# Wider idle products and a reordered first block in a fused adaptive-convolution and feed-forward kernel

## What was changed

- The tile of the idle products becomes 128 x 256, and each has 256 columns instead of 128. There are 9 instead of 20 at the start and 4 instead of 5 behind H1; the 2 behind the first half of LOGIT stay; the 4 ahead of the first fold and the 6 ahead of the mix go.
- The four folds of the second pair leave the middle of block 0's up product: two go behind the first four, two behind the second mix chunk. Their PSUM bank 7 must be free from the start, so chunks 2 and 3 of the first mix use banks 5 and 4 again, and chunk 3 waits for h_lo of chunk 1.
- VectorE makes block 0's `next_aggregate` ahead of the squares instead of after them.
- The bias rows are made in two halves by POOL and ScalarE; TensorE waits for both. ScalarE splits the first part of up_w first, then casts the bias rows, then copies the rows of the bias and att_P.
- VectorE copies weight_T after the reciprocal and att_tiles instead of ahead of them.

```diff
--- before.py
+++ after.py
@@ -64,7 +64,7 @@
     LAT_BANK = [0, 1]
     GATE_BANK = 2
     MIX_BANK = [3, 0, 2, 3]
-    MIX0_BANK = [5, 4, 7, 5]
+    MIX0_BANK = [5, 4, 5, 4]
     TOP_BANK = 1
 
     x_v = x.rearrange("(n g) c h -> (g c) n h", g=G)
@@ -147,7 +147,7 @@
         weight_T = sb("weight_T", [P, C, K])
         bias_sb = sb("bias_sb", [K2, C + K])
         bias_raw = bias_sb[:, 0:C]
-        idle = sb("idle", [P, P], f32r)
+        idle = sb("idle", [P, 2 * P], f32r)
         b2_sb = bias_sb[0:1, C:C + K]
         sel_g = sb("sel_g", [NB, G])
         sel = sb("sel", [NB, G, C])
@@ -182,7 +182,7 @@
         ATT_T = ps[0:K2, 4, 256:256 + NB]
         ATT_P = ps[:, 3, 0:NT * K].rearrange("p (t k) -> p t k", k=K)
         WEIGHT_T = ps[:, 5, 0:K * C]
-        IDLE = ps[:, 0, 0:P]
+        IDLE = ps[:, 0, 0:2 * P]
         AGGB_ROWS = ps[0:NB, 2, 0:C]
 
         TOP = ps[:, TOP_BANK, 0:TB * 2 * NE].rearrange("p (t s n) -> p t n s", t=TB, s=2)
@@ -355,14 +355,19 @@
             nc.gpsimd.memset(half[:, :], -0.5).then_inc(const_ready, 1)
             pool.wait_ge(bias_loaded, 16)
             pool.wait_ge(attT_copied, 1)
-            nc.gpsimd.tensor_tensor(
-                att_bias.rearrange("k (b o) -> k b o", o=C),
-                att_T[:, 0:TOK // C].unsqueeze(2).to_broadcast([K2, TOK // C, C]),
-                bias_raw.unsqueeze(1).to_broadcast([K2, TOK // C, C]),
-                ALU.mult).then_inc(attb_ready, 1)
-            pool.wait_ge(attb_hi_ready, 1)
-            nc.gpsimd.tensor_tensor(bias_parts[LO, :], att_bias[LO, :], bias_parts[LO, :].bitcast(fp32),
-                                    ALU.subtract).then_inc(attb_lo_ready, 1)
+            for part in (0, 1):
+                cols = slice(part * TOK // 2, (part + 1) * TOK // 2)
+                seqs = slice(part * TOK // C // 2, (part + 1) * TOK // C // 2)
+                nc.gpsimd.tensor_tensor(
+                    att_bias[:, cols].rearrange("k (b o) -> k b o", o=C),
+                    att_T[:, seqs].unsqueeze(2).to_broadcast([K2, TOK // C // 2, C]),
+                    bias_raw.unsqueeze(1).to_broadcast([K2, TOK // C // 2, C]),
+                    ALU.mult).then_inc(attb_ready, 1)
+            for part in (0, 1):
+                cols = slice(part * TOK // 2, (part + 1) * TOK // 2)
+                pool.wait_ge(attb_hi_ready, part + 1)
+                nc.gpsimd.tensor_tensor(bias_parts[LO, cols], att_bias[LO, cols], bias_parts[LO, cols].bitcast(fp32),
+                                        ALU.subtract).then_inc(attb_lo_ready, 1)
 
             pool.wait_ge(fc1_hi_ready, 1)
             nc.gpsimd.tensor_tensor(fc1_lo[:, :, :], fc1_raw, fc1_hi[:, :, :].bitcast(fp32),
@@ -433,13 +438,6 @@
                           exp_inv[:, 0:1]).then_inc(att_done, 1)
             act.wait_ge(attT_done, 1)
             nc.scalar.copy(att_T[:, :], ATT_T).then_inc(attT_copied, 1)
-            act.wait_ge(rows_done, 1)
-            nc.scalar.copy(aggb_rows[:, :], AGGB_ROWS).then_inc(rows_copied, 1)
-            act.wait_ge(first_terms_ready, 1)
-            nc.scalar.copy(att_P[:, :, :], ATT_P).then_inc(attP_copied, 1)
-            act.wait_ge(attb_ready, 1)
-            nc.scalar.copy(bias_parts, att_bias).then_inc(attb_hi_ready, 1)
-
             def split_up(i):
                 m, n = UP_COLS[i]
                 cols = slice(m * P, (m + n) * P)
@@ -460,6 +458,14 @@
                 nc.scalar.copy(h_hi[:, c, :], ps[:, MIX0_BANK[c], :]).then_inc(h_hi_ready, 1)
 
             split_up(0)
+            for half in (0, 1):
+                cols = slice(half * TOK // 2, (half + 1) * TOK // 2)
+                act.wait_ge(attb_ready, half + 1)
+                nc.scalar.copy(bias_parts[:, cols], att_bias[:, cols]).then_inc(attb_hi_ready, 1)
+            act.wait_ge(rows_done, 1)
+            nc.scalar.copy(aggb_rows[:, :], AGGB_ROWS).then_inc(rows_copied, 1)
+            act.wait_ge(first_terms_ready, 1)
+            nc.scalar.copy(att_P[:, :, :], ATT_P).then_inc(attP_copied, 1)
             act.wait_ge(const_ready, 2)
             act.wait_ge(first_agg_ready, 1)
             for g in (0, 1):
@@ -547,9 +553,6 @@
 
             dve.wait_ge(logit_done, 1)
             nc.vector.tensor_reduce(neg_max[:, :], LOGIT, AX.X, ALU.max, negate=True).then_inc(max_done, 1)
-            dve.wait_ge(weightT_done, 1)
-            nc.vector.tensor_copy(weight_T[:, :, :], WEIGHT_T.rearrange("p (k o) -> p o k", o=C)
-                                  ).then_inc(weightT_copied, 1)
             dve.wait_ge(exp_done, 1)
             nc.vector.reciprocal(exp_inv[:, :], exp_sum[:, :]).then_inc(inv_done, 1)
             dve.wait_ge(inv_done, 1)
@@ -558,6 +561,9 @@
                 out=att_tiles[:, :, :], in0=att_exp[:, :].unsqueeze(1).to_broadcast([NB, NT, K]),
                 scalar=exp_inv[:, 0:1], in1=in_tile[:, :].unsqueeze(2).to_broadcast([NB, NT, K]),
                 op0=ALU.mult, op1=ALU.mult).then_inc(att_tiles_ready, 1)
+            dve.wait_ge(weightT_done, 1)
+            nc.vector.tensor_copy(weight_T[:, :, :], WEIGHT_T.rearrange("p (k o) -> p o k", o=C)
+                                  ).then_inc(weightT_copied, 1)
             dve.wait_ge(weightT_copied, 1)
             dve.wait_ge(attP_done, 1)
             nc.vector.tensor_tensor(
@@ -705,13 +711,13 @@
                 nc.vector.tensor_tensor(down_lo[:, ks, :], down_raw[:, ks, :], down_hi[:, ks, :].bitcast(fp32),
                                         ALU.subtract).then_inc(down_lo_ready, 1)
 
+            next_aggregate(0)
             for m in range(IC):
                 split_square(0, m)
                 if m in (0, 1):
                     q_low(m)
                 if m in (2, 3, 4, 5):
                     down_low(m - 2)
-            next_aggregate(0)
             latent_low(0)
             dve.wait_ge(aggb_loaded, 16)
             mix_bias(1, 0)
@@ -754,7 +760,7 @@
             def stay_warm(n):
 
                 for i in range(n):
-                    nc.tensor.matmul(IDLE, idle[:, :], idle[:, :], start=True, stop=True)
+                    nc.tensor.matmul(IDLE, idle[:, 0:P], idle[:, :], start=True, stop=True)
 
             def fold_expert(lc, half, m):
 
@@ -763,10 +769,10 @@
                                         fc2_raw[:, m, cols], start=(m == 0), stop=(m == LC - 1))
 
             pe.wait_ge(dve_const, 1)
-            stay_warm(20)
+            stay_warm(9)
             pe.wait_ge(mlp_loaded, 16)
             nc.tensor.matmul(H1, w0_sb, cond_T, start=True, stop=True).then_inc(h1_done, 1)
-            stay_warm(5)
+            stay_warm(4)
             pe.wait_ge(gelu_done, 1)
             nc.tensor.matmul(H2, w1_sb, hid1[:, :], start=True, stop=True).then_inc(h2_done, 1)
             pe.wait_ge(bias_loaded, 16)
@@ -780,7 +786,6 @@
             nc.tensor.matmul(WEIGHT_T, repeat[:, :, :].rearrange("j g i -> j (g i)"),
                              weight_t[:, :, :].rearrange("i k o -> i (k o)"),
                              start=True, stop=True).then_inc(weightT_done, 1)
-            stay_warm(4)
             pe.wait_ge(experts_loaded, 16)
             fold_expert(0, 0, 0)
             pe.wait_ge(sel_ready, 1)
@@ -797,7 +802,8 @@
             nc.tensor.matmul(AGGB_ROWS, att_T[0:K, :], bias_raw[0:K, :], start=True, stop=True).then_inc(rows_done, 1)
             fold_expert(0, 1, 0)
             fold_expert(0, 1, 1).then_inc(q_done, 1)
-            stay_warm(6)
+            fold_expert(1, 0, 0)
+            fold_expert(1, 0, 1)
 
             def mix_chunk(b, c, bank):
                 for t in range(TB):
@@ -810,7 +816,7 @@
                     nc.tensor.matmul(ps[:, MIX0_BANK[c], t * P:(t + 1) * P], x_cur[:, t, c * P:(c + 1) * P],
                                      mix[:, t, :], start=(t == 0), stop=False)
                 if c == 0:
-                    pe.wait_ge(attb_lo_ready, 1)
+                    pe.wait_ge(attb_lo_ready, 2)
                 nc.tensor.matmul(ps[:, MIX0_BANK[c], :], ones[:, :], bias_parts,
                                  start=False, stop=True).then_inc(mix_done, 1)
 
@@ -819,6 +825,8 @@
             pe.wait_ge(mix0_dve, 2)
             first_mix_chunk(0)
             first_mix_chunk(1)
+            fold_expert(1, 1, 0)
+            fold_expert(1, 1, 1).then_inc(q_done, 1)
 
             def three_products(dst, a_hi, a_lo, b_hi, b_lo, first, last):
                 nc.tensor.matmul(dst, a_hi, b_hi, start=first, stop=False)
@@ -847,12 +855,8 @@
                             last.then_inc(up_done, 1)
                     if c == 0:
                         first_mix_chunk(2)
+                        pe.wait_ge(h_lo_ready, 2)
                         first_mix_chunk(3)
-                pe.wait_ge(h_lo_ready, 3)
-                for half in (0, 1):
-                    for m in range(LC):
-                        last = fold_expert(1, half, m)
-                last.then_inc(q_done, 1)
                 for m in range(WB, IC):
                     pe.wait_ge(up_lo_ready, m + 1)
```

## What the kernel has to compute

```python
h = gelu(gelu(cond @ W0 + b0) @ W1 + b1)
att = softmax(h @ W2 + b2)
agg_w = einsum('bk,koi->boi', att, weight)
agg_b = att @ bias_k
h = einsum('boi,bih->boh', agg_w, x) + agg_b[:, :, None]
top = sum of the two largest of (h @ gate_w)        # over 8 experts
shared = relu(h @ up_w) ** 2 @ down_w               # 512 -> 1024 -> 512
routed = ((h @ fc1_w) @ expert_w * top) @ fc2_w     # 512 -> 256 -> 256 -> 512
out = x + layernorm(shared + routed) * gamma + beta
```

## The kernel as it stood

| | before |
|---|---|
| runs, us | 281.98, 281.10, 276.72 |
| median, us | 281.1 |
| profiled execution: own time, us | 275.4 |
| profiled execution: span, us | 273.5 |
| TensorE, matmul records | 263.4 us, 96% |
| VectorE | 154.3 us, 56% |
| ScalarE | 81.6 us, 30% |
| POOL | 44.5 us, 16% |

### One profiled run, no edit

The page is one execution under the profiler, slowest core; times in us unless marked ns, Lnnn a source line. Parts: engine busy times, 40 slices in busy tenths (PEclk is TensorE's granted clock), DMA queues, the critical chain, the costliest instruction groups (busy, mean ns, idle before and its releaser), DMA issues.

```text
span 273.5 us, 3380 instructions
## 1 busy us (share of the span) xinstructions
PE 263.4 (96%) x1232; PEld 218.5 (80%) x1232; DVE 154.3 (56%) x258; ACT 81.6 (30%) x136; POOL 44.5 (16%) x44
## 2 busy tenths in 40 slices
PE   8999999959999999999999999999999999999991
PEld 8687888758888888888888888888888888778890
DVE  2264489966444793655444884665444864314454
ACT  2353586522111244332111344322110354311110
POOL 1020406010111430010111610000111700001111
PEclk9999999999999999999999999999999999999998
DMA  6972350400111140000111140000111100001111
GB/s 223 358 208 90 100 207 2 155 1 0 39 40 38 38 141 15 0 0 2 38 40 38 38 153 0 0 0 0 38 38 38 41 0 0 0 2 38 38 38 38
DMA packets 9914, 15.57 MB, mean 57 GB/s; under 512 B 944, under 2 KB 4400, under 8 KB 9904
## 3 DMA queue, kind: packets, MB, share of 16 engines
q1 hardware_dynamic: 9600, 15.40, 16.0%
q10 hardware_dynamic: 304, 0.04, 0.1%
HBM read 11.23 MB, written 4.20 MB: 56 GB/s over the span
## 4 chain that ended last, share of the span: by engine, by line
PE 94%; issue 3%; DVE 1%; POOLq 0%; POOL 0%; DVEq 0%
PE ps L824 26%; PE ps L826 26%; PE ps L825 26%; PE ps L804 4%; PE ps L757 3%; PE ps L762 2%; PE ps L810 2%; PE ps L889 1%; PE ps L891 1%; PE ps L814 1%; PE ps L901 1%; PE ps L780 0%; POOLq L80 0%; POOL rstd L394 0%; PE ps L788 0%
## 5 line engine op out<-in xcount | busy, mean ns | idle before, releaser
L824 PE MATMUL ps<-down_hi,sq_hi 128*128 128x512 f32 (+1 forms) x136 | 51.3, 377 | 0.0
L826 PE MATMUL ps<-down_hi,sq_lo 128*128 128x512 f32 (+1 forms) x136 | 51.2, 377 | 0.0
L825 PE MATMUL ps<-down_lo,sq_hi 128*128 128x512 f32 (+1 forms) x136 | 51.2, 377 | 0.0
L824 PE MATMUL ps<-h_hi,up_hi 128*128 128x512 f32 x128 | 50.2, 392 | 0.0
L826 PE MATMUL ps<-h_hi,up_lo 128*128 128x512 f32 x128 | 49.8, 389 | 0.0
L825 PE MATMUL ps<-h_lo,up_hi 128*128 128x512 f32 x128 | 49.8, 389 | 0.0
L394 POOL TENSOR_TENSOR rstd<-mv,half 128x1 f32<-128x1 f32 x16 | 15.7, 983 | 139.3 <-DVE mv L663 133.8
L485 ACT ACTIVATE relu_sq<-ps 128x512 f32<-128x512 f32 x32 | 19.1, 598 | 59.8 <-PE ps L826 47.1
L656 DVE TENSOR_TENSOR y_buf<-ps,y_buf 128x512 f32<-128x512 f32 x15 | 10.4, 692 | 46.2 <-PE ps L826 46.2
L630 DVE CAST sq_hi<-relu_sq 128x512 fp32r<-128x512 f32 x32 | 22.5, 703 | 24.5 <-ACT relu_sq L487 23.9
L502 ACT ACTIVATE y_buf<-ps,top 128x512 f32<-128x512 f32 x16 | 11.0, 687 | 69.2 <-PE ps L826 67.2
(11 more groups left out here) (117 smaller groups left out, 318.8 us busy)
## 6 DMA issues: line engine op xcount, KB each, us to landing
x_cur<-in_x_dram SPq DMA_DIRECT2D x4, 1024.0 KB, 5.1
out_dram<-late SPq DMA_DIRECT2D x15, 256.0 KB, 2.0
late<-in_down_w_dram SPq DMA_DIRECT2D x4, 512.0 KB, 5.3
late<-in_up_w_dram SPq DMA_DIRECT2D x3, 512.0 KB, 8.9
experts_sb<-in_experts_dram SPq DMA_DIRECT2D x1, 768.0 KB, 4.8
agg_b<-aggb_dram SPq DMA_DIRECT2D x1, 768.0 KB, 6.7
latents_sb<-in_latents_dram SPq DMA_DIRECT2D x1, 528.0 KB, 3.7
late<-in_up_w_dram SPq DMA_DIRECT2D x2, 256.0 KB, 6.4
```

What stands on the lines that cost most here:

```text
L824: nc.tensor.matmul(dst, a_hi, b_hi, start=first, stop=False)
L825: nc.tensor.matmul(dst, a_hi, b_lo, start=False, stop=False)
L826: return nc.tensor.matmul(dst, a_lo, b_hi, start=False, stop=last)
```

## Expected

TensorE's own queue was taken as the bound (94% of the chain). Prologue 4.7, folds 1.7 and gap 2.3 sum to 8.7 off 275.4, so 266.7, given as 268.0 at the lowest timed run's distance; range 265.0 to 273.5.

## Timing with the edit

Faster: a run takes 3.0% less time than it did.

The changed kernel takes 268.13 us (median of 10 runs, 266.79 to 269.39); the kernel before takes 276.72 (10 runs, 275.45 to 281.98). The ratio is 0.9698, with a 95% interval of 0.9668 to 0.9727: 3% faster. This ratio, like all that follow, is formed without the disturbed runs, those over 1.5% above the fastest of their kernel, which for before are those at 280 and more. The profiled execution took 268.5, with a span of 266.7, so profile against profile (275.4) the gain is 6.9 us, and median against median 8.6.

The account below looks back on a forecast made before the run.

Parts of the forecast that it names:

- The sum, 8.7: Whole kernel with the early clock: 4.7 + 1.7 + 2.3 us off the profiled execution's 275.4, giving 266.7.
- the prologue's 4.7: Start to first up product: it comes at 16.2 instead of 20.89 with the early clock, a gain of 4.7 us.
- rival (2): Head of the kernel: the clock rises only during the folds, prologue gain 1.7 us, run 271.0 us; chance 0.22.
- The head: Start to ATT_P: fewer idle products bring ATT_P 3.1 us earlier, to 8.8 at the lower clock.
- VectorE's mix copies: Ahead of the first mix product: 0.9 of the two copies' 1.47 us is a wait for POOL and goes.
- the late case: Prologue with late clock rise: TensorE's queue is the bound, first mix product at 15.1, gain 1.7 us.
- The folds: Block 0's up product: the four folds at 35.04 go, 1.73 us at the higher clock.
- The gap: Ahead of the next block's mix products: 2.3 of the 2.99 us wait go, between 2.2 and 3.0.
- VectorE's wait beside POOL: Ahead of block 0's squares: the moved multiplication waits for POOL's subtraction until 32.95; first square at 35.4 instead of 34.33.
- (1): Head of the kernel: the clock rises early, under the wide idle products, run 268.0 us; chance 0.45.
- (5): Slower: TensorE stands about a microsecond ahead of the first mix product, clock stays low into block 0; chance 0.03.
- (3): Runs at 281 to 282 have a cause the trace does not show, and it stays: 272.4 us; chance 0.20.

Follow-up runs that it names:

- e8: Changed kernel with 36 idle products of 256 columns at the start instead of 9: 271.58 us, one execution.
- e12: Changed kernel with 36 idle products of 128 columns at the start: 273.75 us, one execution.
- e2: Kernel before with the idle-product edits alone (256 columns; 9, 4 and 2 of them): 277.85 us, ratio 1.0053.
- e9: Changed kernel itself, measured again on one chip with later variants: 268.21 us, ratio 0.9710.
- e7: On the kernel of e4, four idle products instead of two behind the first half of LOGIT, four more behind the first fold: 269.23 us, ratio 0.9680.
- e4: Changed kernel with block 0's next aggregate still earlier, behind VectorE's second h_lo: 267.50 us, ratio 0.9694.
- e5: Kernel before with its 2.99 us gap filled with 24 idle products of 256 columns: 275.64 us, ratio 0.9973.
- e3: Kernel before with the move of the second pair of folds alone, with its banks and wait: 276.82 us, ratio 1.0041.

## Review

### Why the prediction came out where it did

**The number held, one step under it did not.** The forecast of 268.0 against 268.13 is two errors that met by luck. The sum, 8.7 from the profiled execution, was too large: profile against profile gave 6.9. And I set the result at the lowest timed run's distance from the profiled execution, 1.3 above; after, the median stands 0.4 below it.

**The step that failed is the prologue's 4.7**, and in it the clock. I priced the folds at 0.22 a record because the wide idle products would raise the clock and it would stay. The premise is right (e8 against e12), and in 7 of 12 executions there is a recorded fall, so it had risen. What I left out is that it falls again: in e2, e8 and e9 the first fold's two records take 0.70 and the second's 1.14 to 1.22, so nearly all folds meet the lower clock either way. Ahead of the fall, between 5 and 8 us, TensorE has the small network's thin products and waits for the softmax (2.29 us busy of 3.00 in e2); that this is the cause is likely and not shown, as e7's profiled execution had no early rise. The gain was 2.3 where I had 4.7, with the first up product at 18.58 and not near 16. My rival (2) had 1.7, and was short by 0.6: the clock rose in the last folds and not in the mix, and the folds stand 0.43 apart where I read 0.50 (the first of the four at 14.23 has a pause in it). Against these, the two folds behind the second mix group took 1.06, not 0.67.

**What held.** The head: ATT_P at 8.95 for 8.8. VectorE's mix copies: 0.77 shorter for 0.9, and off the path, as the late case had it. The folds: 1.9 for 1.73 in the up product. The gap: 2.2 for 2.3, though by other pieces: no wait for x, where I had 0.4, and 0.48 for lat_lo, where I had 0.3. VectorE's wait beside POOL: the multiplication ended one duration behind POOL's subtraction, as worked out. The traces agree with what the Trainium skill (SBUF — State Buffer, Who interferes with whom) states of a VectorE instruction with two SBUF inputs, that it contends with a GpSimd instruction that reads SBUF: it took 3.43 beside POOL, and 1.21 in e4 where POOL stood.

**The rivals.** (2) is what the profiles show of the folds' clock; (1) is what some executions show up to the first fold. (5), the slower one, did not come: the stand ahead of the mix that it needs was not there, since TensorE's queue was the bound. On (3), the cause of the runs near 281: with the gap filled e5 has none of them, and e2 and e3 show the clock falling behind the gap, which is the cause that (3) names. But no run near 281 has a profile, before's runs of the same mean clock, 0.990, stand at 276.1 and at 280.7, and e5 has runs near 279: the cause stays open.

**Not tried:** the halves of the bias rows and the reciprocal's new place alone. The profiles speak for nothing on the path, as far as ATT_P goes: in e2, with the old order, ATT_P comes at 8.01, in e9 at 8.02, both with the clock up; and with the clock down it stands behind a fold.

### What to carry to other kernels

Price a cut in the queue of the bounding engine together with the place that the work moves to and with the next wait: the folds alone took 1.9 us out of the up product and put 1.7 into the head, at the lower clock, and the gap behind them grew by 0.8. In the whole, with room made in the head and the gap closed, the 1.9 stayed. An idle product that raises the clock is worth little when the clock falls again before the long work; ask of each thin stretch behind it whether the clock survives. A VectorE operation with two SBUF operands that is moved into a pause should be moved into one where POOL stands as well.

### What the runs showed of the hardware

- Products of 128 columns in float32r did not raise the clock in 7.94 us without a break (e12); as many of 256 columns, at the same 0.21 us apiece at first, did within 6.17 us (e8; one execution each). The narrow ones keep the engine busy by the profile all the same: from 5 to 8 us of e12, products and weight loads are each busy for 3.00 of 3.00 us.
- The granted clock's column reads 1.00 until the first change that is recorded: in e12 folds of 1.22 us stand in stretches at 1.00, in e9 the same folds, behind a rise and a fall, in stretches at 0.50 to 0.57. The spacing of equal records tells the level, the column only from the first change on.
- The clock fell behind 2.99 us of standing in e2 and behind 3.80 in e3, and not in the profiled execution of before, behind 2.99.
- A load of 2.5 KB took 4.0 us to land among larger ones, and in the changed kernel it is 1% of the chain: the bias rows, which the first half of LOGIT waits for.
